# Layer 0's image loop written out as constant code

**Trace summary.** The page is one execution under the profiler, slowest core; times in us unless marked ns, Lnnn a source line. Parts: engine busy times, 40 slices in busy tenths (PEclk is TensorE's granted clock), DMA queues, the critical chain, the costliest instruction groups (busy, mean ns, idle before and its releaser), DMA issues. The chain is left out here.

```text
span 7826.9 us, 206496 instructions
## 1 busy us (share of the span) xinstructions
PE 6437.9 (82%) x86974; PEld 3362.1 (43%) x86974; DVE 2758.6 (35%) x4786; ACT 2267.5 (29%) x4814; POOL 1626.5 (21%) x2950
## 2 busy tenths in 40 slices
PE   0199989989989989998998998997664678888767
PEld 0044444444444444444444444444112455554333
DVE  7622222222222222222222222222003677777534
ACT  0033333333323333333333333332111343333210
POOL 0022222222212222222222222221000003333331
PEclk9999999989989999999998999998776889999778
DMA  8699989989989999998998999997994358888768
GB/s 335 226 227 232 231 201 233 229 198 232 231 200 228 232 222 218 231 228 205 232 231 200 231 233 213 234 239 184 264 271 126 77 133 222 232 230 238 225 200 277
DMA packets 1105934, 1727.58 MB, mean 221 GB/s; under 512 B 206465, under 2 KB 866801, under 8 KB 1082385
## 3 DMA queue, kind: packets, MB, share of 16 engines
q1 hardware_dynamic: 937040, 1210.90, 64.8%
q0 software_dynamic: 160320, 459.05, 20.9%
q10 hardware_dynamic: 7616, 44.05, 1.8%
HBM read 600.61 MB, written 293.86 MB: 114 GB/s over the span
## 5 line engine op out<-in xcount | busy, mean ns | idle before, releaser
L403 POOL DMA_DIRECT2D gp<-gq x2112 | 1138.6, 557 | 4298.1 <-DVE gq L678 3565.3
L471 PE MATMUL ps_cv<-pa,mats 32*32 32x260 f32 x67584 | 1670.9, 394 | 359.5 <-issue 167.8
L495 PE MATMUL ps_out<-gp,wout 128*128 128x256 f32 (+1 forms) x8448 | 1526.3, 390 | 8.8 <-issue 8.4
L678 DVE TENSOR_TENSOR gq<-ps_cv,gq 128x260 f32<-128x260 f32 (+1 forms) x2176 | 754.3, 409 | 2092.7 <-PE ps_cv L471 2075.1
L471 PEld LDWEIGHTS ps_cv<-pa,mats 32*32 32x32 f32 x67584 | 872.0, 105 | 1244.1 <-issue 1031.1
L495 PEld LDWEIGHTS ps_out<-gp,wout 128*128 128x128 f32 (+1 forms) x8448 | 1069.1, 165 | 465.7 <-issue 245.8
L446 PE MATMUL ps_in<-xs,wcur 128*128 128x512 f32 x2048 | 1096.7, 657 | 33.0 <-DVE bcur L720 24.3
L582 ACT ACTIVATE gq<-ps_cv 128x260 f32<-128x260 f32 (+1 forms) x2176 | 645.5, 384 | 1396.5 <-PE ps_cv L471 1382.0
L559 ACT ACTIVATE ha<-ps_in,bcur 128x512 f32<-128x512 f32 x1024 | 650.5, 688 | 1239.8 <-PE ps_in L449 1239.8
L692 DVE TENSOR_TENSOR xr<-ps_out,xr 128x512 f32<-128x512 f32 (+2 forms) x400 | 271.1, 678 | 1672.4 <-PE ps_out L495 1663.2
L449 PE MATMUL ps_in<-xs,wcur 64*128 64x512 f32 x2048 | 602.9, 663 | 0.0
(11 more groups left out here) (161 smaller groups left out, 4414.0 us busy)
## 6 DMA issues: line engine op xcount, KB each, us to landing
pa<-ha SPq DMA_DIRECT2D x2048, 130.0 KB
gp<-gq POOLq DMA_DIRECT2D x2048, 130.0 KB
pa<-ha SPq DMA_DIRECT2D x2048, 129.5 KB
st_x<-x SPq DMA_DIRECT2D x32, 3072.0 KB, 10.1
yin<-y_scratch SPq DMA_DIRECT2D x32, 3072.0 KB, 48.4
xs<-x SPq DMA_DIRECT2D x128, 512.0 KB
xr<-x SPq DMA_DIRECT2D x120, 512.0 KB
y_scratch<-xr SPq DMA_DIRECT2D x120, 512.0 KB, 6.6
```

The source lines that it names most:

```text
L403: pool.dma_start(gp[q][:, 2 * c + n, pos, 0:w], gq[pos:P:4, c, 4 * n:4 * n + 4, 0:w]).then_inc(g_in[c], 16)
L471: mm = nc.tensor.matmul(ps_cv[i][B * j:B * j + B, 0:w], mats[B * i:B * i + B, dr, 8 * k + u, :], pa[B * i:B * i + B, k, u, dr * W:dr * W + w],
L495: mm = nc.tensor.matmul(out[at, lo * n:(lo + 1) * n].rearrange("p (r qy w) -> p r qy w", qy=1 if tail else 2, w=PC), wout[:, a, P:P + Q] i ...
L678: ins = nc.vector.tensor_tensor(g, ps_cv[i][:, 0:w], g, ALU.mult)
```

**Starting point.**

| what | value |
|---|---|
| median of the runs | 7805.42 us |
| the profiled execution's own time, and its span | 7828.87 us, 7826.9 us |
| TensorE busy, whole span | 6437.9 us (82%), mean granted clock 0.922 |
| stretch 4183 to 4819 us (the seventh image): TensorE busy, share of DMA, clock | 588.93 of 636 us, 0.95, 0.96 |
| stretch 4819 to 5454 us (the eighth image): the same | 593.03 of 635 us, 0.94, 0.97 |
| idle of TensorE ahead of its L471 matmuls in layer 0 | 359.5 us, of it 167.8 with no releaser ("issue") |
| busy in all 512 products (L446 and L449) | 1096.7 + 602.9 us |
| code fetched by the queues of kind "instruction" (q8, q14) | 11.47 + 2.11 MB for 206496 instructions |
| layer 1, matmuls L1326 in 6620 to 6640 us, and in 6640 to 6720 us | 2, 0 |
| layer 1, the refill of xp that falls there | issued at 6671.26 us |

**Task.**

```python
def _dffn(x, w_in, w_dw, fft_w, w_out):            # x: group-normalised (8, 192, 128, 128), hid 510
    h = jnp.einsum('bchw,oc->bohw', x, w_in[:, :, 0, 0])
    hp = h.reshape(B, hid, H // PS, PS, W // PS, PS).transpose(0, 1, 2, 4, 3, 5)      # 2x2 patches
    hp = jnp.fft.irfft2(jnp.fft.rfft2(hp) * fft_w, s=(PS, PS))
    h = hp.transpose(0, 1, 2, 4, 3, 5).reshape(B, hid, H, W)
    d = lax.conv_general_dilated(h, w_dw, (1, 1), ((1, 1), (1, 1)), feature_group_count=hid)
    x1, x2 = d[:, :hid], d[:, hid:]
    g = jax.nn.gelu(x1, approximate=False) * x2
    return jnp.einsum('bchw,oc->bohw', g, w_out[:, :, 0, 0])

x = x + _dffn(_gn(x), ...)        # layer 0
x = x + _L1_conv_ref(_gn(x), ...) # layer 1: fractional and plain Fourier transforms between 1x1 convolutions
```

**Patch.** The helper `images` of layer 0, which every engine uses, no longer makes a loop. It calls the body once for each image with b a Python integer, so each engine's program holds eight copies of it. All waits and addresses there become constants. In layer 1 `load_planes` waits, for images 4 to 7, for a higher count of first matmuls (i * 64 - 96 in place of i * 32).

```diff
         def images(eng, image):
 
-            with eng.Fori(0, nb - 1) as b:
-                image(b, False)
-            image(nb - 1, True)
+            for b in range(nb):
+                image(b, b == nb - 1)
...
                 def load_planes(i):
 
                     if not (isinstance(i, int) and i == 0):
-                        sp.wait_ge(pass1, (i * 32 if isinstance(i, int) else i * 64 - 96) + SEED)
+                        sp.wait_ge(pass1, (i * 32 if i < 3 else i * 64 - 96) + SEED)
                         sp.sem_inc(turn, 1)
```

**Effect.** Change in run time: -1.2%.

| | before | after |
|---|---|---|
| median of the runs | 7805.42 us (7773.78 to 7812.48, 7 runs) | 7712.71 us (7695.64 to 7731.69, 7 runs) |
| ratio | | 0.9881, 95% interval 0.9857 to 0.9904 |
| profiled execution | 7828.87 us, span 7826.9 | 7712.71 us, span 7710.6 |
| TensorE busy, granted clock | 6437.9 us, 0.922 | 6402.0 us, 0.930 |
| instructions in the span | 206496 | 200365 |

The change saved 93 us; 54 had been forecast. The before of the profile lay above its median and exaggerates the difference of the two spans (116 us).

The account below looks back on a forecast made before the run. The prediction took layer 0 to be bound by TensorE, with gains only at the loop's jumps: 6 x 8.9 = 54 us, 7805 - 54 = 7751 us. It predicted 7752 us, range 7715 to 7792.

Parts of the forecast that it names:

- The jump: Layer 0, start of a looped image: each jump costs 8.9 us (18.0 against 9.1 without); six jumps give 54 us.
- Constant waits can therefore bring little inside the steps: Layer 0's steps: TensorE's matmuls follow one another almost without idle time, so constant waits gain little there.
- The cross-check: Layer 0's last copies stand 635 us apart on average; 8.9 us less for six of seven intervals leaves about 627.
- Code fetched: Instruction fetch: does not grow, since 13.6 MB for 206496 instructions is already about 64 bytes for each executed one.
- The strongest way to end slower: Straight code starves engines inside layer 0's steps: 1 us in each of 112 adds 112, giving 7863 us; slower: 0.04.
- Layer 1's stricter wait: Layer 1's refill: costs nothing, since the matmuls waited for ended by 6640 us and the refill was issued at 6671.26.

**Why the forecast direction was right and the size too small.**

The kernel became faster by 93 us (7805 to 7713, ratio 0.9881, interval 0.9857 to 0.9904), and by 62 us (7807 to 7746, ratio 0.9917, 0.989 to 0.9944) when the same kernel was measured once more. The forecast was 54 us, 7752, with a range of 7715 to 7792. It had one cause where there are two.

**The jump was read rightly.** The forecast compared the start of an image that TensorE reached by the loop's jump (18.0 us) with the start of the eighth, reached without one (9.1 us), and took 8.9 us for each of six jumps. (The stretch ends at the third convolution, which is the fifth block of the new image's work and not the fourth, in both cases alike.) After the change all seven starts take 9.1 us, and the six that had a jump are 53 us shorter together. First steps and tails as a whole became 8.8 us an image shorter, 62 us over seven images, by the two profiled executions. The gap is TensorE's branch, 4.76 us where it is taken, and matmuls at a lower granted clock behind it: a mean of 0.76 over the 21 us around it, 1.00 after the change. With TensorE's code alone made constant the kernel took 7776 us, 32 to 36 us less than before, with an interval of 17 to 54 that just reaches the forecast of this step; its first steps and tails had shrunk by 8.4 us an image.

**"Constant waits can therefore bring little inside the steps" was the step that failed.** It rested on TensorE's matmuls following one another "almost without idle time", and so put the other engines' register instructions at nothing. But the looped images' steps took 37.8 us in the mean where the shortest took 35.0. SyncE was not hidden: its issues (27.7 us a step), the gaps between them (1.9), the wait until a store has landed (about 6) and 1.7 us of register and other short instructions make a cycle of about 37 us. So SyncE slipped, and TensorE waited for the transfers into pa, the tile that the convolutions read: 71.6 us in layer 0 before, 26.5 after (34.4 when the changed kernel was measured again), some 10 of each at the layer's start. The steps behind the first became 6.7 us an image shorter (4.1 in that second profile). With SyncE's code alone made constant the kernel took 7779 us (30 us less, waits 37.1 us); with all constant but SyncE's, 7768 us, and the waits 78.9 us; with all constant and 44 empty instructions a step put on SyncE, 7767 us, against 7746 beside it, and waits of 79.2 us. With the code of just SyncE and TensorE constant the kernel took 7742 us, the sum of the two single gains and within 4 us of the whole change as measured the second time (7746 us). So the main cause of the outcome is this pair: TensorE's taken branch with the clock behind it, 53 us in the profiles, and the time of SyncE's register instructions by way of pa, about 30 us.

**The cross-check checked nothing.** It derived 627 us an image from the loop's mean and its own 8.9 us, and compared it with no other number. The eighth image, constant code already, held a hint at the missing term. Its steps 1 to 14 took 520.8 us before the change against 529.3 in the looped images, 8.5 us less, and in its waits pa stood with 3.6 us while the average of the others was about 8, the layer's start left out. After the change the first seven images' steps 1 to 14 took 522.6 us. But it was only a hint: the eighth image's own figure lies between 516 and 527 us over the profiles of nine kernels in which its code is the same, it was still 9.6 us below the others with only TensorE looping, and its last steps load nothing for a next image.

**Code fetched** was forecast not to grow. It fell from 13.6 to 12.6 MB, and instructions from 206496 to 200365. The strongest way to end slower, stalls for instructions inside the steps, did not appear as a loss: gaps without a releaser ahead of the convolutions fell by 39 us in all, and 6 x (4.2 + 1.3) = 33 us of that are the gaps at the jumps. **Layer 1's stricter wait** cost nothing that shows: from the last convolution of layer 0 to the end the profiled kernels take 7826.9 - 5434.6 = 2392 and 7710.6 - 5324.7 = 2386 us, and 2397 when the changed one was measured again.

**The range was too narrow.** The same changed kernel gave 7713 and 7746 us on two occasions, with before at 7805 and 7807. What differs between the two is open; the second set ran on another chip than most of the partly constant kernels, and which chip the first ran on is not known. Layer 0 took 4950 us in one profile and 4973 in the other, and layer 1, as said, 11 us more as well. A forecast that held both causes, 54 + about 30, and such a spread, would have held both results.

**Open:** 22 empty instructions on SyncE, as many as the loop had, brought back only about half of the waits (54.3 us, kernel at 7725 us), and 44 all of them. In part this fits SyncE's issues, which grew shorter beside them, so that its time a step rose by 0.7 us with 22 and by 1.5 with 44, where the loop had 0.9 more; why they grow shorter is not known. Empty instructions are also more code to fetch, and that was not told apart from their time. That TensorE's gain is partly lost where SyncE keeps its loop is not shown. If it is, there are two candidates, SyncE's cycle and its own jump: 2.5 to 2.8 us, behind which SyncE had at most 1.6 us to spare once TensorE no longer jumped.

**What to carry to other kernels.**

A loop on an engine costs in two ways, and they are read apart: the jump, from the branch to the first instruction of the body, engine by engine (the branch's own row can hide most of it), and the register instructions, which matter where that engine's cycle is about as long as the bound engine's. Add up a DMA queue's cycle (issues, gaps, short instructions, the wait that it cannot avoid) and hold it against the step; a TensorE busy for 92% of a stretch does not show that the queue beside it has room. Where part of the work runs as constant code already, compare the same steps there and in the loop, not only the boundary, and hold the difference against how much such a stretch varies by itself (here 10 us in 520).

**What the runs showed of the hardware.**

- The jump back over one image's code cost every engine 2.5 us or more. On TensorE it stands in the branch's own row: 4.6 to 4.9 us in 16 of 18 cases, 4.1 and 4.3 in two, and 76 ns where it fell through. On SyncE, ScalarE, VectorE and GpSimd that row shows 40 to 80 ns, and the first instruction of the body starts 2.5 to 2.8, 2.7 to 5.1, 2.8 to 3.0 and 2.5 to 4.2 us after it (kernel before). Back over a short body it is cheap: SyncE's earlier loop of 18 instructions has the next one 0.2 us after its branch, and TensorE's branch in a later, short loop takes 207 to 231 ns.
- Advanced Engine Details and Errata of the Trainium skill, section Control Flow Timing, states about 108 ns for a compare-and-branch. On TensorE the measurement here, 4757 ns in the median, is 44 times that, and it decides.
- On SyncE a register instruction that the profile shows with 29 to 37 ns takes 62 to 81 ns from start to start, by its kind, and an empty semaphore increment, shown with 17 ns, takes about 60.
- SyncE's issues became shorter with more instructions between them: 41 of them took 28.4 us with none added, 27.6 with 22 and 26.9 with 44.
- Two sets of runs of the same program on the same core count lay 33 us apart (7713 and 7746 us), while the kernel before moved by 2 us between them.
